# Two of a head's 32 pair sums made by an accumulating DMA

## The diff under test

Of each head, chunks 18 and 19 no longer pass through the spread and GpSimd's add. Their sums get two slots of their own (`sum_sb`). At chunks 4 and 5 ScalarE copies the first scores into both slots; at chunk 8 GpSimd issues one DMA that reads the four second scores of the two chunks from a second copy in DRAM (`s1x`, stored by the sync queue beside `s1d`), broadcast over the partitions, and adds them to what the slots hold. ScalarE's exponential and VectorE's weighing of these chunks read the slots. The rings of spreads and sums are counted without the two chunks.

```diff
@@ -77,6 +77,10 @@
 
 
 HALF_CH = CH
+SUM_AT, FILL_AT, ISSUE_AT = (18,), (4,), (8,)
+SUMS = len(SUM_AT)
+BY_DMA = tuple(x + k for x in SUM_AT for k in range(2))
+ADDS = 2 * CH - len(BY_DMA)
 Q_AT, QK_AT, VW_AT, PT_AT, Y_AT = 0, 3, 7, 11, 13
 QS_AT, EXP_AT, VS_AT, PTS_AT = 2, 8, 10, 13
 MASK_AT, NORM_AT, RES_AT = 5, 10, 15
@@ -116,7 +120,7 @@
 lt_stat lt_std lt_nrm lt_turned lt_shifted
 cen_ready lm_xc lm_sq lm_var lm_std lm_rinv lm_spread lm_out
 pk_m pk_mc xz_ready unit_done unit_out first_done next_done cut_es z_done z_out z_stored z_in s0_done s0_out
-s1_stored settled even_ready
+s1_stored settled even_ready sum_in filled s1x_stored
 sp0 sp1 sp2 sp3 sp4 sp5 sp6 sp7 dp_ready e_ready w_ready w_used acc0_done acc_read
 tab0 tab1 tab2 tab3 tab4 tab5 tab6 tab7
 timed_ready q_done q_ready qk_done sc_ready nm_ready p_exp pt_done pt_ready
@@ -246,10 +250,12 @@
         s0t = sb("s0t", [128, H, WIDE])
         s1f = part(s0t[:], [128, H // 2, WIDE], stage=1)
         s0r = part(s0t[:], [128, 2, WIDE], stage=1)
+        s1x = nc.dram_tensor("s1x", (H, SUMS, 2, 2 * WIDE), F32, kind="Internal").ap()
         s1d = nc.dram_tensor("s1d", (H // 2, 128, PITCH), F32, kind="Internal").ap()
         top_ps = ps[:, 2, 384:384 + (NTILE + 1) * TOPK].rearrange("p (n k) -> p n k", k=TOPK)
         cut_ps = ps[:, 3, 386:386 + 3 * (NTILE + 1)].rearrange("p (v n) -> p v n", v=3)
         sp_sb = sb("sp_sb", [128, NS, WIDE])
+        sum_sb = sb("sum_sb", [128, 2, WIDE])
 
         tab_sb = sb("tab_sb", [128, NTG, GRP, 128])
         ring = rings[:].rearrange("p (a n) -> p a n", n=WIDE)
@@ -281,7 +287,15 @@
 
         def nth(h, c):
 
-            return h * 2 * CH + c + 1
+            return h * ADDS + c + 1 - sum(x <= c for x in BY_DMA)
+
+        def sums(h, c):
+
+            return sum_sb[:, (c - BY_DMA[0]) % 2] if c in BY_DMA else d_sb[:, (nth(h, c) - 1) % ND]
+
+        def earlier(n):
+
+            return n // ADDS * 2 * CH + [c for c in range(2 * CH) if c not in BY_DMA][n % ADDS]
 
         firw = part(s0t[:], [128, NEARS, 2, D], stage=1)
         firm = part(s0t[:], [128, PAIRS], stage=1)
@@ -335,16 +349,24 @@
 
                 sp.wait_ge(s.unit_out, SECOND_OUT[p])
                 sp.dma_start(s1d[p, :, 0:WIDE], s1f[:, p]).then_inc(s.s1_stored, 16)
+                if p:
+                    sp.wait_ge(s.s1x_stored, 64 * SUMS * p)
+                for q in range(2):
+                    for i in range(SUMS):
+                        for j in range(2):
+                            at = q * NK + 2 * SUM_AT[i] + j
+                            sp.dma_start(s1x[2 * p + q, i, j].rearrange("(k n) -> k n", k=2), s1f[at:at + 3:2, p]).then_inc(s.s1x_stored, 16)
 
             def spread(h, c):
 
-                sp.wait_ge(s.dp_ready, nth(h, c))
+                n = nth(h, c) - 1
+                sp.wait_ge(s.dp_ready, n + 1)
                 if c == 0 and h % 2 == 0:
                     sp.wait_ge(s.s1_stored, 16 * (h // 2 + 1))
                 at = h * NK + 2 * c
                 src = s1d.rearrange("a p n -> (a p) n")[at:at + 2]
-                sp.dma_start(sp_sb[:, c % NS], src[:, 0:WIDE].unsqueeze(0).broadcast_to([NK, 2, WIDE])
-                             ).then_inc(sp_in[c % NS], 16)
+                sp.dma_start(sp_sb[:, n % NS], src[:, 0:WIDE].unsqueeze(0).broadcast_to([NK, 2, WIDE])
+                             ).then_inc(sp_in[n % NS], 16)
 
             def store_z(h):
 
@@ -369,13 +391,15 @@
             def expert_weights(i):
                 if i == 0:
                     sp.wait_ge(s.s1_stored, 16 * (H // 2))
+                    sp.wait_ge(s.s1x_stored, 64 * SUMS * (H // 2))
                 sp.dma_start(moew[:, i], moe_w[:, i]).then_inc(s.in_moe_w, 16)
 
             sp.wait_ge(s.even_ready, 1)
             store_second(0)
             for h in range(H):
                 for c in range(2 * CH):
-                    spread(h, c)
+                    if c not in BY_DMA:
+                        spread(h, c)
                     g = c // GRP
                     if c % GRP == 0 and c < CH and h > 0:
                         next_table(h, NTG // 2 + g)
@@ -506,15 +530,28 @@
             nc.gpsimd.tensor_copy(firw[0:D, 0, 0], fir_sb[0:D, PAIRS + 1 + D:PAIRS + 1 + 2 * D]).then_inc(s.fir_w, 1)
 
             def add(h, c):
-                pool.wait_ge(sp_in[c % NS], 16 * (h * (2 * CH // NS) + c // NS + 1))
-                pool.wait_ge(s.w_ready, 2 * (h * 2 * CH + c) + 2)
+                n = nth(h, c) - 1
+                pool.wait_ge(sp_in[n % NS], 16 * (n // NS + 1))
+                if n >= ND:
+                    pool.wait_ge(s.w_ready, 2 * ND + 2 * earlier(n - ND) + 2)
                 if c == 0:
                     pool.wait_ge(s.s0_out, 2 * h + 2)
-                tt(d_sb[:, c % ND], sp_sb[:, c % NS], s0r[:, h % 2], ALU.add).then_inc(s.dp_ready, 1)
+                tt(sums(h, c), sp_sb[:, n % NS], s0r[:, h % 2], ALU.add).then_inc(s.dp_ready, 1)
+
+            def add_by_dma(h, i):
+
+                if i == 0:
+                    pool.wait_ge(s.s1x_stored, 64 * SUMS * (h // 2 + 1))
+                pool.wait_ge(s.filled, h * SUMS + i + 1)
+                nc.gpsimd.dma_start(sum_sb[:].rearrange("p a n -> p (a n)"),
+                                    s1x[h, i].unsqueeze(0).broadcast_to([NK, 2, 2 * WIDE]), accum_op=ALU.add).then_inc(s.sum_in, 16)
 
             for h in range(H):
                 for c in range(2 * CH):
-                    add(h, c)
+                    if c in ISSUE_AT:
+                        add_by_dma(h, ISSUE_AT.index(c))
+                    if c not in BY_DMA:
+                        add(h, c)
 
             pool.wait_ge(s.s1_stored, 16 * (H // 2))
             nc.gpsimd.memset(xpad[:, :, 0:FAR + 1], 0.0).then_inc(s.pad_ready, 1)
@@ -626,7 +663,7 @@
 
                 act.wait_ge(s.s0_done, 2 * h + half + 1)
                 if half == 0 and h > 1:
-                    act.wait_ge(s.dp_ready, NS + (h - 1) * 2 * CH)
+                    act.wait_ge(s.dp_ready, NS + (h - 1) * ADDS)
                 lo, hi = SPLIT[half]
                 nc.scalar.copy(s0r[:, h % 2, lo:hi], ps[:, 2 + half, 0:hi - lo]).then_inc(s.s0_out, 1)
 
@@ -709,11 +746,25 @@
                         step(h, a)
 
             def exps(h, c):
-                act.wait_ge(s.dp_ready, NS + nth(h, c))
+                if c in BY_DMA:
+                    act.wait_ge(s.sum_in, 16 * (h * SUMS + BY_DMA.index(c) // 2 + 1))
+                else:
+                    act.wait_ge(s.dp_ready, NS + nth(h, c))
                 for a, (lo, hi) in enumerate(SPLIT):
                     act.wait_ge(s.w_ready, 2 * (h * 2 * CH + c) + a + 2 * ND - 1)
-                    nc.scalar.activation(ps[:, a, 0:hi - lo], d_sb[:, c % ND, lo:hi], ACT.Exp,
+                    nc.scalar.activation(ps[:, a, 0:hi - lo], sums(h, c)[:, lo:hi], ACT.Exp,
                                          bias=eps_sb[:, 2:3]).then_inc(s.e_ready, 1)
+
+            def fill(h, i, k):
+
+                if k == 0:
+                    act.wait_ge(s.s0_out, 2 * h + 2)
+                    n = h * SUMS + i
+                    if n:
+                        act.wait_ge(s.w_ready, 2 * ND + 2 * ((n - 1) // SUMS * 2 * CH + SUM_AT[(n - 1) % SUMS] + 1) + 2)
+                last = nc.scalar.copy(sum_sb[:, k], s0r[:, h % 2])
+                if k:
+                    last.then_inc(s.filled, 1)
 
             def residual_in():
 
@@ -725,6 +776,9 @@
             for h in range(H):
                 for c in range(2 * CH):
                     exps(h, c)
+                    for i in range(SUMS):
+                        if c - FILL_AT[i] in (0, 1):
+                            fill(h, i, c - FILL_AT[i])
                     if h == 0 and c == RQ_OUT:
                         residual_in()
                     if h > 0:
@@ -1057,7 +1111,7 @@
                 dve.wait_ge(s.w_used, h * 2 * CH + c + 1)
                 for a, (lo, hi) in enumerate(SPLIT):
                     dve.wait_ge(s.e_ready, 2 * (h * 2 * CH + c) + a + 1)
-                    nc.vector.scalar_tensor_tensor(w_sb[:, c % NW, lo:hi], d_sb[:, c % ND, lo:hi], 0.0, ps[:, a, 0:hi - lo],
+                    nc.vector.scalar_tensor_tensor(w_sb[:, c % NW, lo:hi], sums(h, c)[:, lo:hi], 0.0, ps[:, a, 0:hi - lo],
                                                    ALU.is_ge, ALU.mult).then_inc(s.w_ready, 1)
 
             def normed_kv(h):
```

## The computation

```python
scores, idx = jax.lax.top_k(sim, PK_TOPK)            # two halves of 64 scores each
score = (scores[0][..., :, None] + scores[1][..., None, :]).reshape(b, n, HEADS, PK_TOPK * PK_TOPK)
final_scores, pk_idx = jax.lax.top_k(score, FINAL_TOPK)
final_scores = jax.nn.softmax(final_scores, axis=-1)
...
k = jnp.einsum('bnhk,bnhkd->bnhd', kv_scores, keys_table[ind])
v = jnp.einsum('bnhk,bnhkd->bnhd', kv_scores, values_table[ind])
...
attn = jax.nn.softmax(jnp.where(causal, jnp.einsum('bihd,bjhd->bhij', q, k), neg), axis=-1)
```

## Baseline

| | before |
|---|---|
| time, median of 3 (lowest, highest) | 546.18 us (545.74, 548.17) |
| the profiled execution: its time, its span | 545.97 us, 544.2 us |
| TensorE matmuls busy | 524.2 us, 96% |
| GpSimd busy | 448.0 us, 82% |
| VectorE busy | 429.1 us, 79% |
| ScalarE busy | 380.2 us, 70% |
| moved by DMA | 125.79 MB, mean 231 GB/s |

### Profiler output for the unedited kernel

How to read it: one execution, slowest core, us unless ns; L and a number is a source line. 1 busy time by engine, 2 the same in 40 slices (tenths; PEclk the granted TensorE clock), 3 DMA queues, 4 the chain that set the end, 5 groups by cost and what they waited for, 6 DMA issues and landing times.

```text
span 544.2 us, 8529 instructions
## 1 busy us (share of the span) xinstructions
PE 524.2 (96%) x2122; PEld 307.7 (57%) x2122; DVE 429.1 (79%) x1552; ACT 380.2 (70%) x876; POOL 448.0 (82%) x352
## 2 busy tenths in 40 slices
PE   4799899999999999999999999999999999999997
PEld 3457465655565556555655565555555555566553
DVE  3359789889989998999799988988987777764323
ACT  3425687878786869687878777787778878752271
POOL 6830799999999999999999999999999999910000
PEclk9999999999999999999999999999999999999998
DMA  8004889989888999998889888888988997300000
GB/s 247 2 2 141 280 281 288 311 295 329 283 289 273 306 277 299 304 344 301 276 286 315 281 290 283 314 281 269 279 306 287 279 284 252 95 1 1 0 1 15
DMA packets 50017, 125.79 MB, mean 231 GB/s; under 512 B 5760, under 2 KB 6480, under 8 KB 49968
## 3 DMA queue, kind: packets, MB, share of 16 engines
q1 hardware_dynamic: 49680, 124.96, 70.8%
q10 hardware_dynamic: 288, 0.30, 0.2%
HBM read 123.43 MB, written 1.80 MB: 230 GB/s over the span
## 4 chain that ended last, share of the span: by engine, by line
PE 72%; DVE 13%; ACT 5%; issue 5%; POOL 3%; DMA 1%; SPq 0%; DVEq 0%; POOLq 0%; ACTq 0%
PE ps L1463 49%; DVE rings L1060 6%; PE ps L1581 3%; POOL rings L513 2%; ACT ps L715 2%; PE ps L1370 1%; PE ps L1500 1%; PE ps L1497 1%; PE ps L1509 1%; PE ps L1618 1%; PE ps L1610 1%; PE ps L1479 1%; PE ps L1407 1%; PE ps L1655 1%; PE ps L1530 1%
## 5 line engine op out<-in xcount | busy, mean ns | idle before, releaser
L513 POOL TENSOR_TENSOR rings<-sp_sb,s0t 128x770 f32<-128x770 f32 x256 | 420.4, 1676 | 16.0 <-ACT s0t L631 16.0
L1463 PE MATMUL ps<-rings,tab_sb 128*128 128x384 f32 (+1 forms) x1024 | 359.4, 496 | 2.8 <-issue 1.2
L715 ACT ACTIVATE ps<-rings,eps_sb 128x384 f32<-128x384 f32 (+1 forms) x512 | 278.6, 576 | 85.9 <-DVE rings L1060 70.4
L1060 DVE SCALAR_TENSOR_TENSOR rings<-rings,ps 128x384 f32<-128x384 f32 (+1 forms) x512 | 260.4, 550 | 50.9 <-ACT ps L715 43.2
L1463 PEld LDWEIGHTS ps<-rings,tab_sb 128*128 128x128 f32 x1024 | 182.7, 189 | 137.0 <-DVE rings L1060 38.4
L952 DVE MATCH_REPLACE8 zbc<-zbc,kv 128x64 f32<-128x64 f32 x96 | 19.1, 207 | 0.0
L1301 PE MATMUL ps<-const_sb 128*128 128x384 f32 x44 | 19.1, 570 | 0.0
L782 ACT ACTIVATE sp_sb<-ps,bn 128x386 f32<-128x386 f32 x16 | 10.5, 671 | 9.9 <-PE ps L1610 5.2
L956 DVE MAX8 zbc<-zbc 128x8 f32<-128x64 f32 x98 | 16.1, 212 | 0.0
L1581 PE MATMUL ps<-s0t 128*128 128x386 f32 x44 | 16.1, 501 | 0.0
L948 DVE MAX8 zbc<-kv 128x8 f32<-128x64 f32 x96 | 15.8, 211 | 0.3 <-ACT kv L601 0.3
(11 more groups left out here) (307 smaller groups left out, 537.8 us busy)
## 6 DMA issues: line engine op xcount, KB each, us to landing
sp_sb<-s1d SPq DMA_DIRECT2D x256, 385.0 KB, 4.6
tab_sb<-in_table SPq DMA_DIRECT2D x64, 256.0 KB, 4.9
zbc<-zd SPq DMA_DIRECT2D x8, 384.5 KB, 6.1
s1d<-s0t SPq DMA_DIRECT2D x4, 385.0 KB, 5.0
s0t<-in_moe_w SPq DMA_DIRECT2D x5, 256.0 KB, 5.5
zbc<-in_pkw SPq DMA_DIRECT2D x1, 256.0 KB, 4.4
wqo_sb<-in_wqo SPq DMA_DIRECT2D x1, 256.0 KB, 4.6
const_sb<-in_const ACTq DMA_DIRECT2D x1, 224.5 KB, 3.7
```

The costliest lines, as they stand in the source:

```text
L513: tt(d_sb[:, c % ND], sp_sb[:, c % NS], s0r[:, h % 2], ALU.add).then_inc(s.dp_ready, 1)
L715: nc.scalar.activation(ps[:, a, 0:hi - lo], d_sb[:, c % ND, lo:hi], ACT.Exp, bias=eps_sb[:, 2:3]).then_inc(s.e_ready, 1)
L1060: nc.vector.scalar_tensor_tensor(w_sb[:, c % NW, lo:hi], d_sb[:, c % ND, lo:hi], 0.0, ps[:, a, 0:hi - lo], ALU.is_ge, ALU.mult).then_inc(s ...
L1463: last = mm(ps[:, 4 + a, 0:hi - lo], tab_sb[:, c // GRP, c % GRP], w_sb[:, c % NW, lo:hi], start=(c == 0), stop=(c == 2 * CH - 1))
```

## Measured

New time over old: 1.0075, so slower.

The changed kernel took 549.62 us (median of 10, 548.82 to 554.08) against 545.87 us for the kernel before in the same comparison: ratio 1.0075, 95% interval 1.0053 to 1.0097, so slower by about 4 us. The profiled execution took 548.82 us with a span of 547.0 us.

The account below looks back on a forecast made before the run. GpSimd's adds were taken to bound the loop: 3.29 us saved a head less a 1.3 us issue leaves 2.0 us, 16 us over eight heads; a bit over half, 9 us, was counted, giving 537 us, range 528 to 550.

Parts of the forecast that it names:

- the forecast gain of 9 us: Whole kernel: of 16 us freed on GpSimd over eight heads, 9 us was counted as arriving, giving 537 us.
- the fills cost little more than jitter: ScalarE, two fills a head of about 0.95 us each: some 11 us idle in 53 us would absorb most.
- the slower case: Whole kernel: 1.2 us a head more, about 556 us, from slow descriptor writing or late spreads; slower had chance 0.20.
- an issue of 4.5 us: GpSimd's DMA issue, rival: writing descriptors takes longer than the two adds, say 4.5 us; slower overall had chance 0.20.
- late spreads: DMA transfers, rival: the addition delays spreads by as much as a 4.5 us issue would; slower overall had chance 0.20.
- GpSimd sets the pace: Loop: GpSimd's 32 adds a head run end to end, 1.646 us each, busy all 53.00 us of two stretches.
- TensorE has at most 4.8 us a head to give: TensorE in the loop: weight loads waited 38.4 us for VectorE, at most 4.8 us a head; it becomes the next limit.
- A bit over half of 16 us: Whole kernel: share of GpSimd's 16 us saving over eight heads expected to arrive, counted as 9 us.
- The saved adds: GpSimd, each head: two adds fewer, 2 x 1.646 = 3.29 us.
- The issue: GpSimd, one DMA issue a head: estimated 1.3 us, between a sync queue issue of 0.51 us and one add.
- The transfers: DMA, 0.93 and 0.92 busy: the addition is issued ten chunks, about 16 us, ahead; a spread lands in 4.6 us.

## Review

### Why the prediction was wrong

The main cause of the slower time is where the fills stand, ScalarE's copies of the first scores into the two extra slots. ScalarE makes them at chunks 4 and 5, and GpSimd, which runs ahead of it, comes to its issue at chunk 8 before they are done: it waited 8.3 us over seven heads, the sums behind the issue came late, and ScalarE's waits for sums rose from 14.0 to 20.4 us, 12.1 us of them at chunks 13 to 17. With nothing changed but the fills moved to chunks 0 and 1, the kernel took 546.40 us (ratio to before 1.0022, interval 1.0003 to 1.0042) in place of 549.62 (1.0075, 1.0053 to 1.0097). Copying only two columns in the fills (546.88 us) or leaving out the DMA and its issue (546.76 us) took most of the loss away too.

Two steps of the prediction failed: that TensorE had room to follow GpSimd, which cost the forecast gain of 9 us, and that the fills cost little more than jitter, which made the loss. That 549.62 us still lies inside the range of 528 to 550 us is luck: the way was forecast wrong, and the slower case was priced for other causes, an issue of 4.5 us or late spreads, neither of which the trace shows.

**GpSimd sets the pace: half right.** Its 32 adds of 1.64 us make 52.5 us a head and it had no idle time, but another limit stood at the same height. Narrowing TensorE's product alone, with all adds left on GpSimd, brought nothing clear of noise (545.94 us, ratio 0.9990, 0.9951 to 1.0029; the loop 1.5 us shorter); taking adds off GpSimd alone, even without any DMA in their place, brought nothing (546.76 us). The two together gave 542.58 us, ratio 0.9916 (0.9889 to 0.9944), the loop 5.4 us shorter.

**TensorE has at most 4.8 us a head to give: the step that failed for the gain.** It came from 38.4 us that weight loads waited for VectorE. Weight loads overlap the products (in 53 us the one was busy 30.59 us and the other 52.72 us), so such a wait need not leave TensorE idle. The page of the kernel before has TensorE idle, by these modelled ends, for 2.8 us in all ahead of its 1,024 products, and TensorE, not GpSimd, on most of the chain that ended last:

```profile
PE 72%; DVE 13%; ACT 5%; issue 5%; POOL 3%; DMA 1%; SPq 0%; DVEq 0%; POOLq 0%; ACTq 0%
...
L1463 PE MATMUL ps<-rings,tab_sb 128*128 128x384 f32 (+1 forms) x1024 | 359.4, 496 | 2.8 <-issue 1.2
```

The prediction set TensorE's busy rows (52.72 and 53.00 of 53 us) aside for the same reason, that the ends are modelled, and did not use the chain; what shows that TensorE really was full is the pair of runs with the narrower product. With 30 adds and no issue on GpSimd, and with the fills nearly gone, the loop went at the old pace, in the latter through most of a head on a chain of TensorE instructions alone, which the kernel before has as well. "A bit over half of 16 us" should have been nothing.

**The saved adds: right in size, not in value.** GpSimd was 51.09 and 49.52 us busy in 53 us, down from 53.00. With sums for only four chunks to run ahead, it then waited for a free slot: 11.5 us as changed, 17.6 us with the fills early, 24.6 us without the DMA.

**The issue: estimated at 1.3 us, cheaper.** Its record is 0.955 us, and with the fills early, where GpSimd does not wait for them, the hole between adds was 0.52 to 0.56 us in seven of eight heads. The rival that was priced, an issue of 4.5 us, did not happen.

**The fills cost little more than jitter: the step that failed for the loss.** Their size was nearly right: a fill takes 0.818 us (0.95 us forecast), and on the kernel before, with nobody waiting for them, they cost 0.31% (0.08 to 0.53%). Left out of the sum was that GpSimd, with a lead of a few chunks, has to wait for them, in seven heads 8.3 us. The six heads from the second to the seventh took 317.7 us with the fills at chunks 4 and 5 and 314.7 us with the fills at chunks 0 and 1 (315.7 us in the kernel before), from the start of one head's first product to that of another.

**The transfers: right.** The addition landed in 9.4 us, a spread in 5.0 us, and no wait for a spread is listed.

Open: the 0.2 to 0.3% by which the kernels with early fills, with tiny fills and without the DMA lie over the kernel before. In the profiled executions with early and with tiny fills the excess stands in the first head alone: 55.3 and 55.6 us, against 54.2 us before, while their next six heads are 1.0 us shorter than before. Why the first head is longer was not tested.

### What to carry to other kernels

When several engines fill the same period, as GpSimd and TensorE did here, relieving one turns its saving into its own waiting; test that with a run that leaves the work out altogether before building a replacement. Read an engine's slack from its own idle time and from the chain that ended last, not from waits of a queue that overlaps it. A helper step for an engine that runs ahead must be placed by that engine's lead, not by the chunk number at which it is used.

### What the runs showed of the hardware

The accumulating DMA took 1.7 to 2.0 times the engine time per byte of the plain transfers beside it. The page's DMA queues of the changed kernel (packets, MB, share of 16 engines):

```profile
q1 hardware_dynamic: 47440, 118.75, 64.1%
q0 software_dynamic: 1152, 6.31, 6.7%
```

6.7% for 6.31 MB against 64.1% for 118.75 MB is 1.06 against 0.54% per MB, a factor of 1.97. With the fills early the shares are 5.9 and 64.7% (1.72), with tiny fills 6.0 and 64.7% (1.75). How much of it is the addition and how much the longer packets (6,160 bytes, against 3,080 of most plain ones) was not separated. The page "DMA: Bandwidth & Descriptors" of the Trainium skill, in the section "Anatomy of one DMA", fits a GpSimd transfer by about 2.0 us and its bytes over 436 GB/s; for these 770 KB that makes an estimate of 3.8 us. The trace does not agree for this accumulating one beside the spreads: 9.4 us to landing (7.5 to 9.9), with the DMA engines 0.90 and 0.92 busy in two stretches of 53 us of the loop. Whether the addition or the load beside it makes the difference was not separated.
